# Sums by rows of the weights, a rearranged opening, and another order between attention and cascade

**Profiler page.** The page is one execution under the profiler, slowest core; times in us unless marked ns, Lnnn a source line. Parts: engine busy times, 40 slices in busy tenths (PEclk is TensorE's granted clock), DMA queues, the critical chain, the costliest instruction groups (busy, mean ns, idle before and its releaser), DMA issues.

```text
span 1078.6 us, 18225 instructions
## 1 busy us (share of the span) xinstructions
PE 1021.0 (95%) x6598; PEld 799.8 (74%) x6598; DVE 666.9 (62%) x1209; ACT 486.0 (45%) x762; POOL 700.0 (65%) x636
## 2 busy tenths in 40 slices
PE   7898999999989987899999999999999999999993
PEld 5576777667767665688888887788888888888882
DVE  5577776667668656766566557656656656654441
ACT  2476877767556822533333324423333333333231
POOL 4454666566646444867777777777777777777852
PEclk9888999999989989899999999999999999999997
DMA  9254456453321444323313315214214214123210
GB/s 306 94 180 138 143 198 215 138 172 137 128 87 62 129 143 152 110 69 110 109 60 110 109 60 155 103 60 125 95 60 143 77 61 157 62 75 105 88 54 19
DMA packets 56012, 124.04 MB, mean 115 GB/s; under 512 B 7683, under 2 KB 9861, under 8 KB 54900
## 3 DMA queue, kind: packets, MB, share of 16 engines
q1 hardware_dynamic: 44148, 80.93, 22.0%
q0 software_dynamic: 11776, 41.95, 12.4%
HBM read 104.91 MB, written 17.95 MB: 114 GB/s over the span
## 4 chain that ended last, share of the span: by engine, by line
PE 77%; DVE 6%; issue 5%; POOL 4%; ACT 3%; DMA 3%; SPq 2%; POOLq 0%; DVEq 0%; ACTq 0%
PE ps L581 39%; PE ps_y L588 7%; PE ps_k L643 6%; PE ps_o L588 6%; PE tp L593 5%; PE ps_s L619 2%; PE ps_v L632 2%; PE tp L856 2%; PE ps L918 1%; DMA x_in<-in_x_turned 1%; ACT k_diag L935 1%; PE ps_vt L611 1%; PE ps_u L664 1%; PE ps_s L616 1%; PE ps_t L675 1%
## 5 line engine op out<-in xcount | busy, mean ns | idle before, releaser
L1626 POOL TENSOR_TENSOR rstd<-var_eps,half 128x1 f32<-128x1 f32 x96 | 54.3, 566 | 124.2 <-DVE var_eps L1430 123.4
L1106 ACT ACTIVATE g_out<-ps 128x512 f32<-128x512 f32 x32 | 19.1, 597 | 178.0 <-PE ps L918 178.0
L1555 POOL TENSOR_TENSOR om<-om,bc 128x512 f32<-128x512 f32 x32 | 44.1, 1377 | 81.0 <-DVE om L1247 81.0
L935 ACT ACTIVATE at_diag<-at 32x512 f32<-32x512 f32 x128 | 80.2, 626 | 9.5 <-DVE at L1221 8.4
L935 ACT ACTIVATE k_diag<-kt 32x512 f32<-32x512 f32 x128 | 80.1, 626 | 1.1
L1436 DVE TENSOR_SCALAR shift_n<-mean_var,rstd 128x1 f32<-128x1 f32 x96 | 20.5, 214 | 95.4 <-POOL rstd L1626 93.2
L1571 POOL TENSOR_TENSOR e<-e,rinv 128x512 f32<-128x512 f32 x32 | 33.6, 1051 | 62.4 <-DVE rinv L1208 62.4
L1057 ACT ACTIVATE h<-h,shift_n,rstd 128x512 f32<-128x512 f32 x32 | 26.1, 816 | 84.1 <-DVE shift_n L1436 84.1
L1416 DVE TENSOR_TENSOR t_lo<-tp,t_hi 128x512 fp32r<-128x512 f32 x64 | 43.8, 684 | 31.7 <-ACT t_hi L1053 31.7
L1567 POOL TENSOR_SCALAR xb<-xb,bias_o 128x512 f32<-128x512 f32 x32 | 52.5, 1642 | 7.7 <-DMA xb<-in_x_wide 7.7
L962 ACT ACTIVATE e<-low 128x512 f32<-128x512 f32 x32 | 20.2, 632 | 80.3 <-DVE low L1195 80.3
(11 more groups left out here) (271 smaller groups left out, 3280.3 us busy)
## 6 DMA issues: line engine op xcount, KB each, us to landing
raw<-in_dec_w SPq DMA_DIRECT2D x30, 512.0 KB, 5.3
x_in<-in_x_turned SPq DMA_DIRECT2D x32, 256.0 KB, 4.5
xb<-in_x_wide SPq DMA_DIRECT2D x32, 256.0 KB, 4.0
x_dram<-xb SPq DMA_DIRECT2D x32, 256.0 KB, 3.2
xt<-x_dram SPq DMA_DIRECT2D x8, 1024.0 KB, 8.2
out<-o SPq DMA_DIRECT2D x32, 256.0 KB, 2.0
raw<-in_int_W SPq DMA_DIRECT2D x7, 1024.0 KB, 6.6
wk_raw<-in_w_k_t SPq DMA_DIRECT2D x4, 256.0 KB, 4.2
```

The lines of the kernel that those rows point to most:

```text
L935: last = nc.scalar.activation(dst[g, :, q, :], src[g, :, :], ACT.Copy)
L1555: nc.gpsimd.tensor_tensor(om[:, :], om[:, :], bc[:, STYLE_O, t // TB, :], ALU.mult).then_inc(mix_step, 1)
L1626: nc.gpsimd.tensor_tensor(rstd[:, k:k + 1], var_eps[:, k:k + 1], half[:, :], ALU.pow).then_inc(norm_step[k], 1)
```

**Timings so far.**

| what | value |
|---|---|
| time, median of 3 runs | 1083.62 us (1083.57 to 1085.38) |
| the profiled execution | 1080.62 us, span 1078.6 us |
| PE busy | 1021.0 us, 95% of the span |
| DVE, ACT, POOL busy | 666.9, 486.0, 700.0 us |
| 0 to 20 us: PE busy, granted clock | 13.49 us, 1.00 |
| 20 to 40 us | 17.08 us, 0.93 |
| 40 to 100 us | 54.82 us, 0.83 to 0.90 |
| 380 to 410 us | 26.54 us of 30, 0.83 |
| 410 to 440 us | 18.86 us of 30, 0.83 |
| 440 to 1000 us | 558.26 us of 560, 1.00 |

**Task.**

```python
def modulated_linear(x, s, aff_w, aff_b, w, b):
    style = s @ aff_w.T + aff_b
    w_mod = w[None, :, :] * style[:, None, :]
    demod = jax.lax.rsqrt(jnp.sum(w_mod * w_mod, axis=2) + EPS)
    w_mod = w_mod * demod[:, :, None]
    return jnp.einsum('bni,boi->bno', x, w_mod) + b
# L0: kx = modulated_linear(x, k weights); q = k = v = kx, 16 heads of 32;
#     per token: softmax over the heads' scores, times v; modulated_linear(o weights)
scores = jnp.einsum('bnhd,bnjd->bnhj', q, k) / math.sqrt(D)
# L1: a weight of rank 30, U = cond @ W_dec + b_dec, param = U V; x @ param + bias
# L2: style = cond @ (affine_w * gain).T + affine_b; a modulated linear, clipped
# L3: six branches: layer norms with rows of tables (by token), and x plus three small
#     MLPs (with layer norm) of the condition vectors; weighted, concatenated,
#     then a linear 3072 -> 512, SiLU, a linear 512 -> 512, a layer norm
```

**Change tried.** In the opening the square sums are formed along rows: the squared styles lie in a tile padded to 32 columns (`sq_wide`), four matmuls write four groups of 32 rows of one bank, ScalarE copies the bank to `row_sums`, and four small matmuls with a constant selector (`pick`) add the groups and turn them. The styles of the output weight and of L2 are formed in the same way and at the same time, in one bank; the wide rows of the output style come from two matmuls with a selector instead of four with a broadcast condition. One of four squares of the key weight moves from GpSimd to VectorE. The loads of the output weight and of the MLPs' second weights (4 MB) are issued after step 0's own loads instead of ahead of the steps, the L2 affine weight earlier. Splits, norms and tables of the one-time work are spread over other steps. The clearing of `tab_part` and four copies into it become one copy.

Between attention and cascade the first tile's L3 work gets a place of its own (`begin`), ahead of the last attention step; its first product stands ahead of the second group's `ps_z`, and on ScalarE the copy of `ps_z` stands at the head of `refine(-1)`.

```diff
@@ order(engine)
-    if engine in ("POOL", "SP"):
+    if engine == "SP":
         yield "refine", -2
...
     yield "attend", T + 5
+    yield "first_end", 2
...
     yield "attend", T + 6
-    yield "lift", 1
-    if engine in ("PE", "POOL"):
-        yield "attend", T + 7
+    if engine == "POOL":
+        yield "refine", -2
+    if engine == "ACT":
+        yield "lift", 1
+    yield "begin", 0
+    if engine == "DVE":
+        yield "lift", 1
+    yield "attend", T + 7
+    if engine == "ACT":
+        yield "split", "s"
     yield "refine", -1
-    if engine not in ("PE", "POOL"):
-        yield "attend", T + 7
     if engine == "SP":
         yield "refine", 0
-    yield "split", "s"
+    if engine != "ACT":
+        yield "split", "s"
     yield "split", "h"
@@ SP, loads ahead of the steps
-            for j, n in enumerate(MLPS):
-                sp.dma_start(mlp_w2[j][:, :, :], I[f"{n}_W2"].rearrange("(c p) f -> p c f", p=P)).then_inc(mlp2_in, 16)
-            sp.dma_start(w_raw[1][:, :, :], I["w_o_t"].rearrange("(c p) f -> p c f", p=P)).then_inc(wo_in, 16)
-            sp.dma_start(table_at[0:MLP_ROWS, :], I["table_rows"]).then_inc(wo_in, 16)
+            sp.dma_start(aff[:, :, :], I["aff_2_t"].rearrange("(c p) f -> p c f", p=P)).then_inc(aff_o_in, 16)
+            sp.dma_start(aff_bt[:, :], I["aff_2_bt"]).then_inc(aff_o_in, 16)
@@ SP, prepare(s)
+                if s == 0:
+                    sp.dma_start(w_raw[1][:, :, :], I["w_o_t"].rearrange("(c p) f -> p c f", p=P)).then_inc(wo_in, 16)
+                    sp.dma_start(table_at[0:MLP_ROWS, :], I["table_rows"]).then_inc(wo_in, 16)
+                    for j, n in enumerate(MLPS):
+                        sp.dma_start(mlp_w2[j][:, :, :], I[f"{n}_W2"].rearrange("(c p) f -> p c f", p=P)).then_inc(mlp2_in, 16)
@@ PE
+            def row_sum(wsq_):
+                for c in range(C):
+                    mm = nc.tensor.matmul(ps_x[LOW * c:LOW * c + LOW, :], sq_wide[:, c, :], wsq_[:, c, :], start=True, stop=True)
+                return mm
+
+            def column_sum():
+                for c in range(C):
+                    mm = nc.tensor.matmul(ps_first[:, c, :], row_sums[:, c * P:(c + 1) * P], pick[:, 0:B], start=True, stop=True)
+                return mm
@@ PE, prepare(-1)
-                    square_sums(nc, ps_squares[:, 0, :, :], w_sq[0], stsq_ko[:, 0, :, :]).then_inc(squares_step, 1)
+                    row_sum(w_sq[0]).then_inc(squares_step, 1)
+                    pe.wait_ge(consts_in, 16 * 4)
+                    pe.wait_ge(squares_step, 2)
+                    column_sum().then_inc(squares_step, 1)
@@ PE, prepare(1) to prepare(3)
                 if s == 1:
+                    pe.wait_ge(aff_o_in, 16 * 3)
+                    pe.wait_ge(squares_step, 4)
+                    for j, weight in enumerate((affs[1], aff)):
+                        for c in range(S // P):
+                            at_row = LOW * (j * S // P + c)
+                            mm = nc.tensor.matmul(ps_x[at_row:at_row + LOW, :], cond_wide[:, c, :], weight[:, c, :], start=True, stop=True)
+                    mm.then_inc(style_step, 1)
                     pe.wait_ge(mlp_step, 3)
...
                     turn_rows(mlp_h1, ps_h_t).then_inc(mlp_step, 1)
...
                     for b in range(B):
-                        for c in range(S // P):
-                            mm = nc.tensor.matmul(ps_style_o[b], cond_bc[:, c, b, :], affs[1][:, c, :], start=c == 0, stop=c == S // P - 1)
-                        mm.then_inc(style_o_mm, 1)
+                        nc.tensor.matmul(ps_style_o[b], select[:, b, :], row_sums[:, :], start=True, stop=True).then_inc(style_o_mm, 1)
+                    for c in range(C):
+                        mm = nc.tensor.matmul(ps_pairs[:, c, :, :], row_sums[:, c * P:(c + 1) * P], pick[:, B:3 * B], start=True, stop=True)
+                    mm.then_inc(style_step, 1)
                     pe.wait_ge(mlp_step, 5)
-                    styles_turned(nc, ps_first[:, 1, :, :], affs[1], cond).then_inc(style_step, 1)
...
                 if s == 3:
...
-                    square_sums(nc, ps_squares[:, 1, :, :], w_sq[1], stsq_ko[:, 1, :, :]).then_inc(squares_step, 1)
+                    row_sum(w_sq[1]).then_inc(squares_step, 1)
@@ ACT, prepare(s)
+                if s == -1:
+                    act.wait_ge(squares_step, 1)
+                    nc.scalar.activation(row_sums[:, :], ps_x[:, :], ACT.Copy).then_inc(squares_step, 1)
...
-                if s in (4, 5):
+                if 2 <= s < 2 + C:
                     act.wait_ge(wo_in, 16 * 2)
-                    split_high(1, 2 * (s - 4))
-                    split_high(1, 2 * (s - 4) + 1)
+                    split_high(1, s - 2)
@@ PE, cascade
+            def begin():
+                turn_x3(0)
...
+                if b == 0:
+                    x_product(0)
@@ ACT, cascade
+            def begin():
+                act.wait_ge(x3_ready, C)
...
+                nc.scalar.activation(hi["x3"][:, :, :], xt[0][:, :, 0:P], ACT.Copy).then_inc(hi_ready["x3"], 1)
+                act.wait_ge(k_done, T)
+                normalize(LN1, 0, xn[:, :], x3_turned)
+
             def refine(s, has):
...
+                if b == 0:
+                    low_rank(g)
@@ DVE, cascade
+            def begin():
+                first_norm(0)
+                x3_low(0)
```

More of the change, by code:

```diff
@@ L172, in run_order @@
             chunk(0, s)
+        elif kind == "begin" and begin:
+            begin()
+        elif kind == "first_end" and first_end:
+            first_end(0, s)
 SPLITS = ("x", "t", "s", "h", "out")
@@ L741, in prepare @@
                 if s == 5:
+                    pe.wait_ge(squares_step, 6)
+                    column_sum().then_inc(squares_step, 1)
+                if s == 6:
                     pe.wait_ge(mlp_step, 14)
@@ L744, in prepare @@
                     turn_rows(mlp_h2, ps_rows_t).then_inc(rows_turned, 1)
[L745 to L748, removed]
+                if s == 7:
+                    pe.wait_ge(small_in, 16 * 8)
+                    pe.wait_ge(squares_step, 8)
                     for c in range(S // P):
@@ L751, in prepare @@
                     mm.then_inc(style_mm, 1)
-                if s == 8:
+                if s == 9:
                     pe.wait_ge(low_rows_in, 16 * 6)
-                    pe.wait_ge(style_ready, 2)
+                    pe.wait_ge(style_ready, 1)
                     for c in range(C):
@@ L834, in low_rank @@
                 else:
-                    pe.wait_ge(part_ready, C)
+                    pe.wait_ge(part_ready, 1)
                     pe.wait_ge(u_step, 10)
@@ L841, in low_rank, with turn_x3, x_product @@
                 mm.then_inc(u_done, 1)
+            def turn_x3(b):
+                q, i = divmod(b, G)
+                pe.wait_ge(x3_ready, C * (q + 1))
+                if later(b, 2):
+                    pe.wait_ge(lo_ready["h"], b - 1)
+                else:
+                    pe.wait_ge(softmax_step, nth(SOFTMAX, "low", T))
+                for j in range(C):
+                    mm = nc.tensor.transpose(tp[0][:, j, :], xt[q % 2][:, j, i * P:(i + 1) * P], ident[:, :])
+                mm.then_inc(turned["x3"], 1)
+            def x_product(c):
+                pe.wait_ge(lo_ready["x3"], c + 1)
+                if later(c, 1):
+                    pe.wait_ge(g_ready, c)
+                else:
+                    pe.wait_ge(w_lo_ready, 1)
+                    pe.wait_ge(ol_ready, T)
+                product(ps_3, "x3", Wt["x"], last=False).then_inc(l3x_done, 1)
+            def begin():
+                turn_x3(0)
             def refine(s, has):
@@ L847, in refine @@
                     chunk(g, k - 1)
[L848 to L857, removed]
+                if has(-1) and b > 0:
+                    turn_x3(b)
                 if has(0):
@@ L873, in refine @@
                     turn(g_out, tp[2]).then_inc(turned["g"], 1)
+                if b == 0:
+                    x_product(0)
                 if has(0):
[L875 to L881, removed]
+                    if c > 0:
+                        x_product(c)
                     pe.wait_ge(s_ready, c + 1)
@@ L992, in prepare @@
                     else:
-                        act.wait_ge(style_o_mm, B)
+                        act.wait_ge(squares_step, 7)
                     nc.scalar.activation(u_row[:, :], ps_u[:, :], ACT.Copy).then_inc(u_row_ready, 1)
+                if s == -1:
+                    act.wait_ge(squares_step, 1)
+                    nc.scalar.activation(row_sums[:, :], ps_x[:, :], ACT.Copy).then_inc(squares_step, 1)
+                if s == 1:
+                    act.wait_ge(style_step, 4)
+                    act.wait_ge(squares_step, 3)
+                    nc.scalar.activation(row_sums[:, :], ps_x[:, :], ACT.Copy).then_inc(style_step, 1)
+                if s == 4:
+                    act.wait_ge(squares_step, 5)
```

(130 more changed lines are left out.)

63 lines of the change are left out of this document (30 added, 33 removed).

**Effect.** The edit saved 1.7% of the run time.

The changed kernel took 1066.73 us (median of 4 runs, 1065.53 to 1067.86), the kernel before 1084.5 us on the same chip: a ratio of 0.9834, 95% interval 0.9813 to 0.9855. The profiled execution took 1065.65 us, its span is 1063.6 us.

A forecast was written before the change was run, and what follows sets the result against it. The prediction took TensorE to bound the kernel nearly everywhere, busy for 1021 of 1078.6 us. Opening 12 us and transition 5 us off 1083.6 us gave 1066.6 us, predicted as 1067 us, between 1060 and 1076 us.

The forecast's parts named there:

- a gain of 12 us in the opening: First 100 us: square sums, styles, the late tile 2 of x and spread small jobs together save 12 us.
- terms of 2.5, 2, 6 and 2 us: Opening: first square sum 2.5, second some 2, late tile with fewer style matmuls some 6, spread small jobs perhaps 2 us.
- the change acts where TensorE is not busy: Opening and around 425 us: TensorE is not busy there, so time saved should last to the end.
- The late tile and the styles: Opening: 4 MB issued behind tile 2 of x and styles in fewer matmuls end step 2 some 6 us sooner.
- The square sums, 4.5 us: Opening: fewer matmuls for each square sum, the first giving 2.5 us and the second some 2 us.
- The spread jobs: Steps 3 to 8, held by ScalarE in part: spreading small jobs gives perhaps 2 us.
- The transition, 5 us: Around 425 us: earlier normalization and ps_z copy, first x product fills TensorE's gap; 5 us after 1 to 2 us of waits.
- The wait that was named: Transition: TensorE idles 9.38 us while ScalarE copies ps_z only behind two normalizations; the first x product fills this gap.

**Why the prediction was right, and where its parts were wrong.**

It forecast 1067 us, with a gain of 12 us in the opening (terms of 2.5, 2, 6 and 2 us, rounded down) and 5 us in the transition; the time is 1066.73 us. The opening gave more than forecast and the transition less, and these errors cancel, so that the total is closer than its parts: that was luck. The places of the gain were named rightly, but not what is gained there.

- **The main cause: TensorE has less to do in the opening, and the new order of the other engines' work keeps this from turning into waits.** At the scores of step 8, about 100 us into the kernel, the changed kernel is 14.3 us ahead. TensorE's busy time up to there fell from 88.67 to 74.25 us: 9.5 us less for the square sums and styles, which were exchanged for fewer and wider matmuls, and some 5 us less for the same other matmuls, at a granted clock of 0.96 instead of 0.90. Its idle time did not fall (14.6 before, 14.7 us after). The moved loads and the spread jobs hold it there: with the 4 MB of weights issued early again it rises to 20.9 us, with the small jobs in fewer steps again to 18.8 us, the granted clock falls to 0.91 and 0.93, and the kernel takes 1074.79 and 1073.46 us.

- **What the parts are worth.** Taken back one at a time from the changed kernel, the later issue of the 4 MB costs 8.1 us, the spreading of the small jobs 6.7 us, the square sums by rows 3.5 us and the new transition 1.0 us (by the ratios to the kernel before, measured on the same chip each time, 7.4, 8.6, 2.5 and 0.8 us). The intervals of the first two lie clear of the changed kernel's; those of the others overlap it. The four add up to 19 us where the whole is 17.8 us, no difference beyond the noise. But they are no separate shares, as the loads show below, and the styles in fewer matmuls were not taken back alone.

- **The premise "the change acts where TensorE is not busy": wrong for the opening.** The prediction counted a wait of 2.92 us as gained. That wait went, but others came (0.80 us for ScalarE's copy of the row sums, 1.02 and 1.66 us for the score diagonals, among others), and the sum of all stayed. The sum also has the granted clock at nothing, and with it the same other matmuls took some 5 us less.

- **The late tile and the styles, "some 6 us": right in size.** Of this term 2.92 us are the wait and 2.94 us the 16 matmuls that go. With the first square sum's 2.5 us it makes 8.5 us by the end of step 2; the scores of step 3 start 7.9 us sooner. But only some 0.5 us of that is idle time. With the 4 MB issued first again, GpSimd got tile 2 of x at 35.93 instead of 23.57 us, TensorE's key product waited for 5.41 us, and 8.1 us were lost. What the prediction did not say is that this move needs the other parts. In the kernel before, by itself, it gave 1 to 3 us (1082.59 against 1084.03 us, ratio 0.9976): TensorE still had the style matmuls, 8 wide and 16 narrow, in front of the scores of step 2, and a wait of 1.38 us for VectorE between them.

- **The square sums, 4.5 us: right in kind.** 6.96 and 3.63 us of narrow matmuls became 1.93 and 1.84 us, and 1.07 and 0.95 us. With the old form put back the median rises by 3.5 us, and step 8 comes 4.5 us later. The wide matmuls write four groups of 32 rows (128*32 in the profile): the eight of 512 columns that the trace shows for the second sum took 1.07 us, while the twelve full-width ones of the key product ahead of them took about 3 us (45.00 to 47.97 us). The Trainium skill ("TensorEngine Tiling (Array Packing)", Key Properties) says that different tiles of the array can load weights and multiply in parallel; no run here shows the same matmuls in one group.

- **The spread jobs, "perhaps 2 us": the mis-sized term.** It measured 6.7 us. The prediction put it on ScalarE, whose busy time is the same spread or not (486.2 us). What counts is the place. With two more norm operations (1.42 and 0.69 us) in one step of VectorE, instead of one split of 0.68 us, the softmax's maximum comes 2.0 us later (0.5 us of it from before this step), and with it ScalarE's exponential and the score diagonals, for which TensorE then waits 3.23 us instead of 1.66 us; two splits in one step do it again, for 2.89 us. These steps have no output product yet, so TensorE has nothing to fill the gap. The product with `v` behind the second wait took 1.93 us, at the lower clock, where it takes 1.08 us in the changed kernel: part of the 6.7 us comes by the clock.

- **The transition, 5 us: the other mis-sized term, by what it left out.** It gives 2.4 us in the traces and 1.0 us in the times, too little for the timing to tell from nothing. The wait that was named goes as forecast: the copy of `ps_z` follows its matmuls at once, and a wait of 9.38 us becomes 2.35 us. But the time was given back in a new wait of 7.07 us, 11 us later, ahead of the first tile's second transposition, for which the prediction had allowed 1 to 2 us. TensorE no longer has the first x product to do there. It waits for VectorE's low part of the first transposition, and that stands behind the first norm of tile 1; ahead of this norm VectorE has two weight splits (2.39 and 3.37 us), and GpSimd has the row ids and three gathers ahead of its rstd. With the gathers put behind that rstd, the wait fell to 2.70 us and one of 4.95 us came up a few products later (1067.72 us in all). So tile 1's chain over VectorE, ScalarE and GpSimd holds TensorE at more than one place here, and the matmuls that were moved into one gap are missing in the next. Which single piece of that chain would have to shrink was not tried.

**What to carry to other kernels.**

Before a gain is put down to waits, take the bounding engine's busy and idle time up to the same piece of work in both traces: here the idle time stayed at 14.6 to 14.7 us and the busy time fell by 14.4 us. Where engines run in-order lists, read not how busy an engine is but what stands ahead of the link that another engine waits for: the same small operations, one per step instead of two or three in one, were worth 6.7 us. A moved load and a shorter queue on the engine that uses it can be worth much only together: 8.1 us with the rest, 1 to 3 us alone. And when a gap on the bounding engine is closed by pulling work forward, ask what that engine will have left to do at the place that the work came from.

**What the runs showed of the hardware.**

**GpSimd and VectorE slow each other.** In the new transition the two overlap as they did not before. GpSimd's and VectorE's timeline of the changed kernel:

```profile
408.94 2.29 DVE L1522 TENSOR_TENSOR fl<-xt,fh 128x2048 fp32r<-128x2048 f32 x1
409.38 3.00 POOL L1710 TENSOR_TENSOR h<-xn,path_rows 128x512 f32<-128x512 f32 x1 [1.20 <-ACT xn L1111]
...
416.51 2.39 DVE L1470 SCALAR_TENSOR_TENSOR ws_low<-raw,wv,ws_high 128x2048 fp32r<-128x2048 f32 x1
416.75 3.30 POOL L1734 TENSOR_TENSOR h<-h,comp_rows 128x512 f32<-128x512 f32 x1
...
418.82 3.37 DVE L1470 SCALAR_TENSOR_TENSOR wh_low<-raw,wv,wh_high 128x2048 fp32r<-128x2048 f32 x1
```

In the kernel with the old transition the same two GpSimd operations take 1.27 us each, and VectorE's operation of the last row takes 2.35 us. The Trainium skill ("SBUF — State Buffer", SBUF: two separate sides) describes a port pair that the two engines share as an exclusive lock, where one that comes second blocks for the whole instruction, also against a VectorE operation with two SBUF inputs. The rows agree: each slowed operation starts while an operation of the other engine runs that reads two tiles, and ends about its usual time after that one (411.23 and 1.27 make 412.50, and it ends at 412.38 us). Some 3.8 us of GpSimd's part of the chain went there (3.00 and 3.30 less 1.27 each); what that costs the kernel was not measured.

**The granted clock moved 4 us to and fro for the same instructions.** Between steps 24 and 28 the list of TensorE's work is the same, and the lead still fell from 12.5 to 8.8 us. From the scores of step 24 to those of step 28, first in the kernel before, then in the changed one:

```profile
267.63:322.24 54.61, 50.10 (x457) 37.68 (x456) 35.58 (x63) 32.34 (x54) 28.47 (x22) 0.91 0.30 100
...
255.09:313.48 58.39, 53.44 (x458) 40.78 (x457) 35.98 (x64) 32.88 (x55) 28.92 (x22) 0.85 0.30 93
```

TensorE's busy time is 3.3 us longer there, at a granted clock of 0.85 instead of 0.91. The stretches of 10 us there and ahead of the cascade (busy us of each engine, granted clock, DMA share, GB/s), first of the kernel before:

```profile
280.00:290.00 10.00, 10.00 (x109) 8.31 (x108) 5.95 (x12) 6.68 (x12) 7.03 (x6) 1.00 0.27 80
290.00:300.00 10.00, 10.00 (x106) 7.41 (x105) 4.66 (x8) 4.08 (x8) 4.81 (x5) 0.83 0.23 80
...
380.00:390.00 10.00, 6.54 (x45) 4.63 (x45) 5.89 (x9) 3.60 (x6) 3.86 (x3) 0.60 0.35 96
```

and of the changed kernel:

```profile
270.00:280.00 10.00, 10.00 (x97) 8.29 (x97) 4.40 (x8) 4.94 (x9) 4.88 (x5) 0.83 0.10 31
280.00:290.00 10.00, 10.00 (x107) 7.65 (x107) 5.50 (x9) 5.03 (x9) 5.77 (x6) 0.83 0.24 80
...
380.00:390.00 10.00, 10.00 (x46) 7.51 (x45) 6.64 (x10) 3.41 (x4) 4.40 (x3) 1.00 0.63 184
```

Around step 25 two of these stretches of the changed kernel have 0.83, and one of the kernel before; ahead of the cascade the kernel before had 0.60 where the changed one had 1.00. The 32 products with `v` of the same step took 1.95 us at 272.79 us in the changed kernel, at 1.2 GHz, and 1.06 us at 283.01 us in the kernel before, at 2.4 GHz. TensorE had waited in both traces a step earlier, for 1.92 and for 1.47 us. So a lead read at one point of two traces is uncertain by some 4 us, more than the transition was worth.

In the first 20 us the granted clock of 1.00 does not tell the speed: the same 32 two-column matmuls of a square sum took 6.96 us at 10 us and 3.63 us at 56 us in the kernel before, and a row of the key product 0.63 us at 18 us and 0.39 us at 28 us. In the changed kernel, too, the first sum's eight wide matmuls took 1.93 us and the second's 1.07 us.
